# Reordering the start of the tile loop in a one-core layer-norm, channel-attention and routed-MLP kernel

**Profiler page.** How to read it: one execution, slowest core, us unless ns; L and a number is a source line. 1 busy time by engine, 2 the same in 40 slices (tenths; PEclk the granted TensorE clock), 3 DMA queues, 4 the chain that set the end, 5 groups by cost and what they waited for, 6 DMA issues and landing times.

```text
span 80.7 us, 2131 instructions
## 1 busy us (share of the span) xinstructions
PE 66.0 (82%) x559; PEld 60.9 (75%) x559; DVE 57.5 (71%) x260; ACT 52.0 (64%) x163; POOL 47.0 (58%) x68
## 2 busy tenths in 40 slices
PE   4999858749595957999999999999999999997000
PEld 4986438648481844999999999999999999986000
DVE  2279796975026752984899999889998885788840
ACT  0625829601024498688899999998999978774300
POOL 6970419600576867768677568687544455334550
PEclk9999999999659999999999999999999999999995
DMA  0995999992593257347566566564353400010110
GB/s 7 287 322 166 311 292 293 343 414 119 171 380 72 69 120 226 86 173 189 98 178 162 167 177 187 166 187 164 96 149 131 149 32 31 4 41 32 41 32 1
DMA packets 8413, 12.65 MB, mean 157 GB/s; under 512 B 1295, under 2 KB 3986, under 8 KB 8400
## 3 DMA queue, kind: packets, MB, share of 16 engines
q1 hardware_dynamic: 5984, 9.59, 38.0%
q0 software_dynamic: 1216, 2.38, 11.1%
q10 hardware_dynamic: 1200, 0.53, 2.3%
HBM read 10.32 MB, written 2.36 MB: 157 GB/s over the span
## 4 chain that ended last, share of the span: by engine, by line
PE 41%; issue 21%; POOL 18%; DVE 12%; ACT 4%; POOLq 1%; ACTq 0%; DVEq 0%
POOL out_dram L392 17%; PE bank L1007 8%; PE bank L1025 8%; PE bank L861 4%; PE bank L848 3%; PE bank L956 2%; PE bank L999 2%; PE bank L953 1%; PE bank L869 1%; PE bank L1016 1%; PE bank L944 1%; DVE in_slot L528 1%; PE bank L936 1%; ACT prob L821 1%; PE bank L1018 1%
## 5 line engine op out<-in xcount | busy, mean ns | idle before, releaser
L392 POOL DMA_INDIRECT out_dram<-xg,to_row x19 | 19.1, 1006 | 15.0 <-DVE xg L654 12.3
L762 ACT ACTIVATE gs<-bank,b1t 128x128 f32<-128x128 f32 x76 | 23.0, 367 | 4.6 <-PE bank L1025 4.1
L384 POOL DMA_INDIRECT xg<-token_rows,from_row x19 | 18.3, 963 | 10.9 <-issue 5.5
L1007 PE MATMUL bank<-xTs,w1r 128*128 128x128 f32 x152 | 20.2, 277 | 0.3 <-DVE xTs L601 0.3
L1025 PE MATMUL bank<-w2s,gs 128*128 x152 | 20.0, 275 | 0.0
L1007 PEld LDWEIGHTS bank<-xTs,w1r 128*128 128x128 f32 x152 | 18.4, 192 | 0.6 <-DVE xTs L601 0.5
L1025 PEld LDWEIGHTS bank<-w2s,gs 128*128 128x128 f32 x152 | 18.5, 191 | 0.0
L771 ACT ACTIVATE th<-zs,xg 128x128 f32<-128x128 f32 x19 | 7.7, 405 | 2.5 <-DVE zs L632 2.3
L747 ACT ACTIVATE xns<-xg 128x128 f32<-128x128 f32 x16 | 7.9, 500 | 0.3 <-issue 0.3
L626 DVE SCALAR_TENSOR_TENSOR sg<-bank,xg,sg 128x128 f32<-128x128 f32 x19 | 6.5, 345 | 1.4 <-ACT sg L753 1.4
L1016 PE MATMUL bank<-mat_hi,xT_hi 128*128 128x256 f32 x19 | 6.9, 366 | 0.6 <-DVE sg L626 0.6
(11 more groups left out here) (157 smaller groups left out, 105.3 us busy)
## 6 DMA issues: line engine op xcount, KB each, us to landing
w1r<-in_L_ffn_W_dram SPq DMA_DIRECT2D x19, 256.0 KB
token_rows<-xe SPq DMA_DIRECT2D x2, 544.0 KB, 4.7
xe<-in_L_attn_x_dram SPq DMA_DIRECT2D x2, 256.0 KB, 3.5
xe<-in_L_attn_x_dram ACTq DMA_DIRECT2D x2, 256.0 KB, 4.6
b2s<-in_L_ffn_b_dram SPq DMA_DIRECT2D x1, 512.0 KB, 6.2
xg<-token_rows,from_row POOLq DMA_INDIRECT x19
out_dram<-xg,to_row POOLq DMA_INDIRECT x19, 2.4
wqkv<-in_L_attn_w_qkv_dram SPq DMA_DIRECT2D x1, 192.0 KB
```

The costliest lines, as they stand in the source:

```text
L384: gather = g.indirect_dma_start(xg[:, k, :], None, rows, At(ap=from_row[:, k:k + 1], axis=0))
L392: scatter = g.indirect_dma_start(out_v, At(ap=to_row[:, k:k + 1], axis=0), xg[:, k, 0:P], None, bounds_check=T - 1, oob_is_err=False)
L762: last = a.activation(gs[odd][:, c * P:(c + 1) * P], hT_ps[odd][:, c * P:(c + 1) * P], ACT.Gelu, bias=b1t[:, c, k:k + 1])
L1007: last = t.matmul(hT_ps[odd][:, c * P:(c + 1) * P], w1r[k % RING][:, c * P:(c + 1) * P], xTs[k % XT_RING][:], start=True, stop=True)
```

**Old kernel.**

| | us |
|---|---|
| median of 3 (lowest, highest) | 82.71 (82.67, 86.33) |
| profiled execution, its time | 82.57 |
| profiled execution, its span | 80.7 |
| PE busy | 66.0 (82%) |
| PEld (weight load) busy | 60.9 (75%) |
| DVE busy | 57.5 (71%) |
| ACT busy | 52.0 (64%) |
| POOL busy | 47.0 (58%) |
| mean DMA rate | 157 GB/s |

**Task.**

```python
xn = layernorm(x)
# s: attention over channels, 8 heads of 16, for each of the 2 batches
u = xn * rsqrt(mean(xn * xn) + eps) * norm_weight
q, k, v = split(u @ w_qkv.T)                 # each as [head, channel, token]
sim = (l2norm(q) * exp(temperature)) @ l2norm(k).T   # 16 x 16 per head, summed over tokens
s = (softmax(sim) @ v) @ w_out.T
# g: every token goes through the one of 8 experts that the router picks
e = argmax(xn @ Wr); p_max = max(softmax(xn @ Wr))
y = gelu(xn @ W1[e] + b1[e]) @ W2[e] + b2[e]  # 128 -> 512 -> 128
out = x + s * silu(p_max * y)
```

**Patch.**

- VectorE no longer loads its 24 expert offsets ahead of the similarity chain, and TensorE no longer does the b1 products and its own 24 offset loads there. TensorE does `nat` before `gq`, and bf16 dummy products of 128 columns fill the waits (before: three of 512 columns, once).
- `similarities` stands before the transposes of tiles 0 and 1. The minimum of the softmax is taken for each batch by itself.
- Tile 1 is normalised on VectorE, and VectorE copies `xTs` of tiles 0 and 1 as well as `b1t` and `mid`, all of which ScalarE did before.
- The b1 products stand behind the transpose of tile 1, in bank 2 and no longer bank 4.
- `matrices` stands behind turn 1, and the offsets are loaded in three groups of eight.
- The load of b2 is issued behind the W1 loads of four tiles.

```diff
-EARLY = 2
-NORM_DVE = (2, 3, 4)
+NORM_DVE = (1, 2, 3, 4)
...
-WARM_LOOP = 3
+WARM_GRAM = 8
+WARM_GQ = 6
+WARM_SIM = 12
+WARM_X1 = 6
+WARM_P1 = 10
+LOAD = 8
...
-        b1_ps = banks[4][:, 0:FC * NT].rearrange("p (c t) -> p c t", c=FC)
+        b1_ps = banks[2][:, 0:FC * NT].rearrange("p (c t) -> p c t", c=FC)
...
-                e128_at[0:1, NT:NT + 1], engines=[engine], min_val=0, max_val=NT,
+                e128_at[0:1, 0:1], engines=[engine], min_val=0, max_val=NT,
...
-            sp.dma_start(w2s[:].rearrange("f (e c d) -> f e c d", e=E, c=FC),
-                         w2.rearrange("e (c f) d -> f e c d", c=FC)).then_inc(w2_in, 16)
             sp.dma_start(b1s[:], b1).then_inc(b1_in, 16)
-            sp.dma_start(b2s[:], b2.partition_broadcast(P)).then_inc(b2_in, 16)
+
+            def load_w2(first, stop):
+
+                sp.dma_start(w2s[:].rearrange("f (e c d) -> f e c d", e=E, c=FC)[:, first:stop],
+                             w2.rearrange("e (c f) d -> f e c d", c=FC)[:, first:stop]).then_inc(w2_in, 16)
+
+            load_w2(0, E)

             sp.wait_ge(scalars_ready, 1)
             for b in range(NB):
                 sp.dma_start(rows_v[b], xe[:, b * JB:(b + 1) * JB, :]).then_inc(rows_out, 16)

             sp.wait_ge(tables_ready, 1)
-            row_off = offsets(mybir.EngineType.SP, e128_at, (E - 1) * P, 0, RING)
+            used, *row_off = offsets(mybir.EngineType.SP, e128_at, (E - 1) * P, 0, LOAD)
...
-            row_off += offsets(mybir.EngineType.SP, e128_at, (E - 1) * P, RING, NT + 1)
+            sp.dma_start(b2s[:], b2.partition_broadcast(P)).then_inc(b2_in, 16)
+            row_off += offsets(mybir.EngineType.SP, e128_at, (E - 1) * P, LOAD, NT + 1)
             for k in range(RING, NT):
-                with if_used(sp, row_off[NT], k):
+                with if_used(sp, used, k):
                     sp.wait_ge(hT_done, k - RING + 1)
                     load_w1(k)
             def wait_late(k):

                 if k < NT:
-                    with if_used(sp, row_off[NT], k):
+                    with if_used(sp, used, k):
...
-            v.memset(warm_row[:], 0.0).then_inc(warm_row_ready, 1)
...
-            v.tensor_scalar(e128_at[:, 0:NT], ef[0:1, :], float(P), None, ALU.mult)
-            v.tensor_scalar(e512_at[:, 0:NT], ef[0:1, :], float(F), None, ALU.mult)
+            v.tensor_scalar(e128_at[:, 1:], ef[0:1, :], float(P), None, ALU.mult)
+            v.tensor_scalar(e512_at[:, 1:], ef[0:1, :], float(F), None, ALU.mult)
             with nc.allow_low_precision(reason="a sum of small whole numbers, and int32 holds it"):
-                v.tensor_reduce(e128_at[:, NT:], tiles_i[0:1, 1, :], AX_X, ALU.add)
-                v.tensor_reduce(e512_at[:, NT:], tiles_i[0:1, 1, :], AX_X, ALU.add)
+                v.tensor_reduce(e128_at[:, 0:1], tiles_i[0:1, 1, :], AX_X, ALU.add)
+                v.tensor_reduce(e512_at[:, 0:1], tiles_i[0:1, 1, :], AX_X, ALU.add)
             v.tensor_scalar(of_e[:], ef[0:E, :], own_e[:, 0:1], None, ALU.is_equal).then_inc(tables_ready, 1)
             after(late_at)
             v.scalar_tensor_tensor(out=to_row[:], in0=slots_ps, scalar=-1.0, in1=late[:], op0=ALU.add, op1=ALU.add
                                    ).then_inc(to_ready, 1)
-            dve.wait_ge(tables_ready, 1)
-            b_off = offsets(mybir.EngineType.DVE, e128_at, (E - 1) * P)
-            used = b_off[NT]
-
...
+            sim_at = []
             for b in range(NB):
-                last = v.scalar_tensor_tensor(out=sim[:, b, :], in0=sim_ps[:, b, :], scalar=qscale[:, b:b + 1],
-                                              in1=head_gap[:], op0=ALU.mult, op1=ALU.add)
-            link(last)
-            v.tensor_reduce(smin[:], sim[:], AX_X, ALU.min).then_inc(sim_ready, 1)
-            dve.wait_ge(prob_ready, 1)
-            link(v.reciprocal(pinv[:], psumA[:]))
+                sim_at.append(mark(v.scalar_tensor_tensor(out=sim[:, b, :], in0=sim_ps[:, b, :], scalar=qscale[:, b:b + 1],
+                                                          in1=head_gap[:], op0=ALU.mult, op1=ALU.add)))
             for b in range(NB):
-                last = v.tensor_scalar(att[:, b, :], prob[:, b, :], pinv[:, b:b + 1], None, ALU.mult)
-            last.then_inc(att_ready, 1)
-
+                after(sim_at[b])
+                v.tensor_reduce(smin[:, b:b + 1], sim[:, b, :], AX_X, ALU.min).then_inc(sim_ready, 1)
+            def weights():
+
+                dve.wait_ge(prob_ready, 1)
+                link(v.reciprocal(pinv[:], psumA[:]))
+                for b in range(NB):
+                    last = v.tensor_scalar(att[:, b, :], prob[:, b, :], pinv[:, b:b + 1], None, ALU.mult)
+                last.then_inc(att_ready, 1)
...
-                dve.wait_ge(xT_done, k - 1)
+                need(dve, xT_done, k - 1)
                 v.tensor_scalar(xns[k % 2][:], xg[:, k, 0:P], xg[:, k, RSTD:RSTD + 1], xg[:, k, SHIFTED:SHIFTED + 1],
                                 ALU.mult, ALU.add).then_inc(xn_dve, 1)

             def split_xT(k):

-                if k < EARLY:
-                    dve.wait_ge(xT_early, k + 1)
-                else:
-                    dve.wait_ge(xT_ready, k + 1 - EARLY)
+                dve.wait_ge(xT_ready, k + 1)
...
-                if EARLY <= i + 2 < NT:
+                if on(i + 2):
...
+            keep_xT(0)
+            normalise(1)
+            keep_xT(1)
+            dve.wait_ge(b1t_done, 1)
+            v.tensor_copy(b1t[:], b1_ps).then_inc(b1t_ready, 1)
+            normalise(2)
+            weights()
+            keep_xT(2)
+            normalise(3)
+            dve.wait_ge(mid_done, 1)
+            v.tensor_copy(mid[:], mid_ps).then_inc(mid_ready, 1)
+            for k in attention_of(MAT_TURN):
+                split_xT(k)
+            dve.wait_ge(tables_ready, 1)
+            used, *b_off = offsets(mybir.EngineType.DVE, e128_at, (E - 1) * P, 0, LOAD)
             dve.wait_ge(b2_in, 16)
-            normalise(2)
-            turn(0, 0)

             dve.wait_ge(mat_done, 1)
             link(v.tensor_copy(mat_hi[:], mat_ps))
             v.tensor_tensor(mat_lo[:], mat_ps, mat_hi[:], ALU.subtract).then_inc(mat_split, 1)
-            for i in range(1, NT + 2):
+            turn(1, 1)
+            for first in range(LOAD, NT + 1, LOAD):
+                b_off += offsets(mybir.EngineType.DVE, e128_at, (E - 1) * P, first, first + LOAD)
+                turn(1 + first // LOAD, 1 - first // LOAD % 2)
+            for i in range(2 + NT // LOAD, NT + 2):
...
-            act.wait_ge(b1t_done, 1)
-            a.activation(b1t[:], b1_ps, ACT.Copy).then_inc(b1t_ready, 1)
...
-            def keep_early(k):
-
-                act.wait_ge(xT_done, k + 1)
-                a.activation(xTs[k][:], xT_ps[k % 2][:, 0:P], ACT.Copy).then_inc(xT_early, 1)
-
-            act.wait_ge(tables_ready, 1)
-            used = count_used(mybir.EngineType.Activation)
             normalise(0, 0)
-            normalise(1, 1)
-            keep_early(0)
-            keep_early(1)
-
-            act.wait_ge(sim_ready, 1)
             for b in range(NB):
+                act.wait_ge(sim_ready, b + 1)
                 last = a.activation(prob[:, b, :], sim[:, b, :], ACT.Exp, bias=smin[:, b:b + 1], scale=-1.0,
                                     accum_out=psumA[:, b:b + 1])
             last.then_inc(prob_ready, 1)

             a.preload_act_table_set("gelu_and_others")
-            act.wait_ge(mid_done, 1)
-            a.activation(mid[:], mid_ps, ACT.Copy).then_inc(mid_ready, 1)
             act.wait_ge(b1t_ready, 1)
-            turn(0, 0)
+            gelu(0, 0, range(FC))
+            act.wait_ge(tables_ready, 1)
+            used = count_used(mybir.EngineType.Activation)
...
-
-            def keep_warm(count, bank):
-
-                for _ in range(count):
-                    t.matmul(bank[:], ones_bf[:], warm_row[:], start=True, stop=True)
...
-            pe.wait_ge(b1_in, 16)
-            pe.wait_ge(tables_ready, 1)
-            for c in range(FC):
-                last = t.matmul(b1_ps[:, c, :], b1s[:, c * P:(c + 1) * P], of_e[:], start=True, stop=True)
-            last.then_inc(b1t_done, 1)
-            w_off = offsets(mybir.EngineType.PE, e512_at, (E - 1) * F)
-            used = w_off[NT]
-
+            keep_warm_short(WARM_GRAM, banks[5])
             wq_T, wk_T, wout_T = wT[:, 0:P], wT[:, P:2 * P], wT[:, 2 * P:3 * P]
             pe.wait_ge(wT_ready, 1)
             pe.wait_ge(gram_ready, 1)
+            for i, w_T in enumerate((wq_T, wk_T)):
+                t.matmul(nat_ps[i], w_T, gram[:], start=True, stop=True).then_inc(nat_done, 1)
             for b in range(NB):
                 last = t.matmul(gq_ps[:, b, :], gram[:, b, :], wq_T, start=True, stop=True)
             last.then_inc(gq_done, 1)
-            for i, w_T in enumerate((wq_T, wk_T)):
-                t.matmul(nat_ps[i], w_T, gram[:], start=True, stop=True).then_inc(nat_done, 1)
```

(40 more changed lines are left out.)

**Effect.** Slower: a run takes 1.2% more time than it did.

The changed kernel takes 83.66 us (median of 4, 83.57 to 83.73). Its ratio to the kernel before is 1.0117, with a 95% interval of 1.0092 to 1.0141: 1.2% slower, about 1.0 us on 82.7 us. Of four executions of the kernel before, two took 82.67 and 82.71 us and two were slow (85.38 and 86.33 us); the ratio rests on the first two. The forecast was 82.1 us, between 81.1 and 82.8.

What follows compares the result with a forecast made beforehand. TensorE bounds the unchanged loop, the similarity chain what precedes it. Of 3.3 us gained at sim most is given back; product 1 of tile 3 starts at 34.1, not 34.78, less up to 0.3 in the loop: 82.1 us, range 81.1 to 82.8.

Steps and rivals of the forecast that it cites:

- The first half of the argument: Ahead of the loop: without b1 products and TensorE's offset loads, with waits filled, the sim step begins at about 24, not 27.31.
- the order that was foreseen: Between sim and attention weights: VectorE's tile copies, normalisation and b1t copy, the last behind product 1, transpose, b1 products (1.0, 0.3, 1.0 us).
- The sum from there to product 1 of tile 3: From middle at 29.0 us through offset loads, turn 1, matrices and waits for VectorE to about 34.1 us.
- Its named terms: Behind middle: eight offset loads 0.3, turn 1 2.2, matrices 0.7, VectorE's high and low parts 0.9, copy of tile 3 0.6.
- Another eight offset loads cost up to 0.3 us in the loop: In the loop, behind product 1 of tile 3: a further group of eight offset loads, up to 0.3 us.
- the mark of the kernel before: Start of product 1 of tile 3 before the change, taken as 34.78 us; about 34.1 was forecast after it.
- the net gain: Whole kernel: 0.4 to 0.9 us faster, after most of the 3.3 us gained ahead of sim is given back.
- The rival that was named: Low TensorE clock in product 1 of tiles 0 and 1, plus split-matrix wait: about 83.3 us; no chance of its own.

**Why the prediction was wrong.**

The forecast was 82.1 us; the kernel takes 83.66 us, 1.2% more than before. The first half of the argument held in this profile. The similarity chain starts sooner without the b1 products and 24 offset loads ahead of it, and the transposes of the similarities begin at 23.57 instead of 26.80 us, 3.2 us earlier, where 3.3 us was forecast. But 1.2 us of this hung on the clock, and that was luck. The forecast had the dummy products lift TensorE out of the mean clock of 0.56 that the kernel before had there. They didn't do so reliably: with the same dummy products in place, the kernel with `matrices` put back and the one with later W1 loads ran at 0.58 and 0.52 from 18.0 to 20.3 us. From the last step on the token table (`to_row`) to the transposes of the similarities they took 5.62 and 5.65 us, the changed kernel's profile 4.44 us and the kernel before 7.77 us.

**What was given back before `middle`.** The forecast put the product with the attention weights (`middle`) at 29.0 instead of 30.06 us; it came at 29.49. From the similarity transposes to `middle` it takes 5.92 us instead of 3.26. 2.0 us of this is the order that was foreseen: product 1 of tile 0, the transpose of tile 1, the b1 products (1.07 us) and three copies ahead of the weights. Each variant with those steps in that order and no late rows takes at least 5.26 us. The other 0.66 us goes with rows of tiles 1 and 2 that came late in the one profile (waits of 0.84 and 0.31 us). The forecast left this out; without it `middle` would have stood at about 28.8 us, near the forecast (an estimate, 29.49 less 0.66), and this profile would have ended some 0.2 us later than that of the kernel before and not 0.87 us. So it has a share in the measured 1.2%. It is the smaller share (0.66 us against 1.44 us), and whether the new order brings it stays open: four other profiles with the same load order had none of it, and a kernel that loaded W1 of two tiles and b2 later got the rows in time but took no less time up to `middle` than those. That kernel, otherwise the changed one, ran level with the kernel before on its chip (ratio 1.0012, 0.9973 to 1.0051).

**The main cause lies behind `middle`.** From its start to the last scatter the changed kernel takes 49.27 us, the kernel before 47.83 us. This 1.44 us outweighs the 0.57 us gained ahead of it. Two things make it up, and both put serial work of VectorE on TensorE's path:

- `matrices` behind turn 1. TensorE finishes it at about 33.0 us and has nothing that it may do; VectorE converts its result (0.42 and 0.42 us), normalises tile 4 and copies tile 3, and TensorE goes on at 34.84 us, 1.80 us idle. With `matrices` alone put directly behind `middle` the stretch shrank by 0.64 us (part of the gain was taken by VectorE's first offset loads, which now stood in the way). Moved late in the kernel before, it lengthened the stretch by 1.66 us and the whole kernel by 2.2% (1.4 to 3.1%). TensorE waits 1.28 us behind it there; the rest comes from a wait for ScalarE that the changed kernel doesn't have.
- VectorE's offset loads behind `middle`, in three groups. The third delays turn 3 by 0.45 us; behind the second TensorE shows no wait. The first hides behind the wait for `matrices` as long as that wait is there. With `matrices` put back and all 24 loads ahead of the similarity chain the stretch was 47.45 us, 1.82 us less than in the changed kernel; the loads' move gave 1.18 us of that. The two parts don't add up singly, since each hides a piece of the other. The move isn't free either: 0.53 us more wait came ahead of the similarity transposes.

**The steps of the prediction that failed.** The forecast gained 0.68 us at product 1 of tile 3 ("at about 34.1 instead of 34.78"); the last scatter came 0.87 us late. The 1.55 us between them are four terms.

- The start of `middle`, 29.0 in the forecast, was 29.49 us: 0.49 us, less than the 0.66 us of the late rows.
- The sum from there to product 1 of tile 3 was too short: 5.1 us (29.0 to 34.1), where the changed kernel takes 5.55 us (29.49 to 35.04). Its named terms (offset loads 0.3, turn 1 2.2, `matrices` 0.7, the waits for VectorE 0.9 and 0.6) make 4.7 us, so only 0.4 us was left for `middle` itself and the transpose of tile 4, which take 0.71 and 0.20 us. And a term was put at nothing: TensorE's eight offset loads ahead of turn 2. They stand behind the wait for the split matrix. VectorE was done with the split matrix, tile 4 and the copy of tile 3 after 1.44 us (1.5 in the forecast), but TensorE went on only after 1.80 us. Turn 1 (1.98 us), `matrices` (0.61) and the first loads (0.25) were a little shorter than forecast, which leaves 0.45 us.
- "Another eight offset loads cost up to 0.3 us in the loop" was too small and names no engine. TensorE's own group in turn 3 left no gap; VectorE's, ahead of copies and `sg` that TensorE waits for, cost 0.46 us, beyond what was taken off at product 1 of tile 3.
- The forecast took 34.78 us as the mark of the kernel before. Its product 1 of tile 3 starts at 34.63 us, 0.15 us sooner.

The sum had shown the loss: 5.1 us behind `middle`, where the kernel before takes 4.57 us. The change loses in this stretch even by the forecast's own terms, and the net gain hung on `middle` alone.

**The rival that was named** (a low clock of TensorE in the first products, and the wait for the split matrix on top, 83.3 us) was near the measured 83.66 us, and right in its second half only. The granted clock stayed at 1.00 from 16 to 66 us in the changed kernel's profile.

That the remaining parts of the change (the copies of `mid` and `b1t` on VectorE, TensorE's grouped loads, the dummy products) are neutral by themselves wasn't tried one by one. Together, with the two causes removed, they leave the stretch behind `middle` 0.38 us shorter than before.

**What to carry to other kernels.**

When a result has to pass through a second engine before the first may go on, the product that makes it belongs ahead of independent work that covers the conversion; moving it behind that work turns hidden time into idle time (here up to 1.8 us). Register loads can hide in an engine's own wait (here eight did, and 24 overran it by 0.14 us), and they cost their full length where another engine waits for the next result (0.45 us for eight on VectorE), so count them at the place where they stand and on every engine. Give each step between two marks of a sum its own term; here `middle` itself had none. Split a sum at a step that everything behind depends on, and compare both parts with the same parts of the kernel before: a gain ahead of it says nothing of what happens behind.

**What the runs showed of the hardware.**

The stretch of TensorE at the lower clock isn't tied to a place in the program. The kernel before ran at 0.56 from 20.3 to 24.2 us; the clock fell within 0.97 us of idle time. The changed kernel's profile has no such stretch. The one with `matrices` put back, whose program is the same up to `middle`, ran at 0.58 from 18.0 to 20.3 and 0.63 from 20.3 to 22.3 us, though TensorE was busy all that time, and the one with the loads early at 0.57 from 14 to 18 us, busy all that time too. In steps of half a microsecond the granted clock inside these stretches is 0.50: 1.2 GHz within a span at 2.4 GHz. TensorE had been idle for 1.49 us up to 16.90 us and for 1.21 us up to 12.68 us in these two; the changed kernel's profile has the same 1.49 us of idle time (up to 17.31 us) and no fall of the clock behind it. The Trainium skill ("TensorE: Matmul & The Clock Gate", section "The HAM clock gate") says of the ramp at a kernel's start that it is "run-variable". The stretches here lie in the middle of a kernel and vary as well: they begin between 20.5 and 21.0, 18.0 and 18.5, and 14.0 and 14.5 us in these three profiles. With such a stretch at 18 us it took 1.2 us longer to reach the similarity transposes (5.62 and 5.65 us from `to_row`, against 4.44 and 4.45 us in two profiles without it), which is more than the change itself is worth.

A register load from on-chip memory is cheap but not free. On TensorE 24 of them left 0.97 us of idle time in the kernel before, about 40 ns each. On VectorE a group of eight delayed the next copy by 0.45 us, about 56 ns each, and 24 ahead of a step that was waited for took 1.68 us, about 70 ns each. The Trainium skill ("Runtime: NRT & Kernel Launch", section "Instruction fetch mechanics") gives about 200 ns a register for loads from device memory; no run here has such a load, and for an offset table on the chip the measured 40 to 70 ns count.
